# PE's loop body of two tiles, with transposes from one of eight slots by nested branches

### What is the reference?

```python
B = embeddings.shape[0]
interactions = jnp.einsum('bfd,bgd->bfg', embeddings, embeddings)
flat_interactions = interactions[:, _TRIU_I, _TRIU_J]     # 351 pairs, f < g
flat_embeddings = embeddings.reshape(B, -1)
return jnp.concatenate([flat_embeddings, flat_interactions], axis=1)
```

### What does the change do?

PE's loop body holds two tiles in place of four, and a third loop, over `h`, runs it twice. The slot of the transposes is chosen by two nested branches, on `p` and `h`, so each block of transposes is written four times in place of two. The counts waited for get a term in `h`. The other engines' programs are the same.

```diff
-            def transpose_next(slot, m, g, r, i):
+            def transpose_slot(slot, m, g, r, before):
                 if g == 0:
                     pe.wait_ge(x_loaded[slot], 16 if slot == 0 else 16 * r + 16)
                 elif slot == 1:
                     pe.wait_ge(tile1_half, 16)
                 for u in (2 * g, 2 * g + 1):
-                    transpose_unit(slot, u, units + pass_fill(m, u), i)
+                    transpose_unit(slot, u, units + pass_fill(m, u), before)
+
+            def transpose_next(m, g, r, p, h):
+                before = fills * (r * 2 + p) + (12 if m == 0 and g == 0 else 8) * h
+                with pe.If(p == 0):
+                    with pe.If(h == 0):
+                        transpose_slot(m + 1, m, g, r, before)
+                    with pe.Else():
+                        transpose_slot(m + 3, m, g, r, before)
+                with pe.Else():
+                    with pe.If(h == 0):
+                        transpose_slot(m + 5, m, g, r, before)
+                    with pe.Else():
+                        if m == 0:
+                            transpose_slot(m + 7, m, g, r, before)
+                        else:
+                            with pe.If(r == 0):
+                                transpose_slot(0, m, g, r, before)
...
             with pe.Fori(0, rounds) as r:
                 with pe.Fori(0, 2) as p:
-                    i = r * 2 + p
-                    for m in range(SUPER):
-                        for g in range(gram_units):
-                            with pe.If(p == 0):
-                                transpose_next(m + 1, m, g, r, i)
-                            with pe.Else():
-                                if m + 1 < SUPER:
-                                    transpose_next(SUPER + m + 1, m, g, r, i)
-                                else:
-                                    with pe.If(r == 0):
-                                        transpose_next(0, m, g, r, i)
-                            if m == 0 and g == 0:
-                                with pe.If(i == 0):
+                    with pe.Fori(0, SUPER // 2) as h:
+                        i = r * 2 + p
+                        for m in range(2):
+                            for g in range(gram_units):
+                                transpose_next(m, g, r, p, h)
+                                if m == 0 and g == 0:
+                                    with pe.If(h == 0):
+                                        with pe.If(i == 0):
...
+                                        with pe.Else():
+                                            turn(units + 2, fills * i, SUPER * i)
+                                gram_products(m, g, i, h)
```

More of the change, by code:

```diff
@@ L182, in _, with wait_slot_free, transpose_unit @@
         def _(pe):
-            def wait_slot_free(fill, i=0):
-                pe.wait_ge(tr_copied[fill % 2], fills * i + 2 * (fill // 2))
-            def transpose_unit(slot, u, fill, i=0):
+            def wait_slot_free(fill, before=0):
+                pe.wait_ge(tr_copied[fill % 2], before + 2 * (fill // 2))
+            def transpose_unit(slot, u, fill, before=0):
                 if fill >= 2:
-                    wait_slot_free(fill, i)
+                    wait_slot_free(fill, before)
                 for half, (f0, f1) in enumerate(halves(u)):
@@ L202, in transpose_next, with gram_products @@
                 for u in (2 * g, 2 * g + 1):
-                    transpose_unit(slot, u, units + pass_fill(m, u), i)
-            def gram_products(m, g, i):
+                    transpose_unit(slot, u, units + pass_fill(m, u), before)
[15 more added lines that the diff above has]
+                                transpose_slot(0, m, g, r, before)
+            def gram_products(m, g, i, h):
                 if g == 0:
@@ L209, in gram_products @@
                         fill = (units + pass_fill(m - 1, u)) if m > 0 else u
-                        pe.wait_ge(tr_copied[fill % 2], fills * i + 2 * (fill // 2 + 1))
-                pe.wait_ge(gram_copied[g], SUPER * i + m + 1)
+                        pe.wait_ge(tr_copied[fill % 2], fills * i + (8 if m > 0 else 12) * h + 2 * (fill // 2 + 1))
+                pe.wait_ge(gram_copied[g], SUPER * i + 2 * h + m + 1)
                 for q in range(gram_unit):
                     b0 = (g * gram_unit + q) * GROUP
-                    for h in range(GROUP // HALF):
-                        two = xT[m % 2][:, b0 + HALF * h:b0 + HALF * (h + 1), :]
-                        last = nc.tensor.matmul(gram_ps[g][HALF_ROW * h:HALF_ROW * h + half_rows, q, 0:half_cols],
+                    for n in range(GROUP // HALF):
+                        two = xT[m][:, b0 + HALF * n:b0 + HALF * (n + 1), :]
+                        last = nc.tensor.matmul(gram_ps[g][HALF_ROW * n:HALF_ROW * n + half_rows, q, 0:half_cols],
                                                 two.rearrange("p b f -> p (b f)")[:, 1:HALF * feats],
@@ L219, in gram_products, with turn @@
                 last.then_inc(gram_filled, 1)
-            def turn(first_fill, i, s, last=False):
+            def turn(first_fill, before, copied_tiles, final=False):
                 for g in range(gram_units):
-                    if last and g == gram_units - 1:
+                    if final and g == gram_units - 1:
                         pe.wait_ge(last_copied, 2)
-                        continue
-                    pe.wait_ge(gram_copied[g], SUPER * s + SUPER + 1)
+                    else:
+                        pe.wait_ge(gram_copied[g], copied_tiles + 1)
                 for u in range(units):
                     fill = first_fill + u
-                    wait_slot_free(fill, i)
+                    wait_slot_free(fill, before)
                     for f in range(turn_cut[u], turn_cut[u + 1]):
@@ L241, in _ @@
                 with pe.Fori(0, 2) as p:
-                    i = r * 2 + p
-                    for m in range(SUPER):
-                        for g in range(gram_units):
-                            with pe.If(p == 0):
-                                transpose_next(m + 1, m, g, r, i)
-                            with pe.Else():
-                                if m + 1 < SUPER:
-                                    transpose_next(SUPER + m + 1, m, g, r, i)
-                                else:
-                                    with pe.If(r == 0):
-                                        transpose_next(0, m, g, r, i)
-                            if m == 0 and g == 0:
-                                with pe.If(i == 0):
[L256 to L261, removed]
+                    with pe.Fori(0, SUPER // 2) as h:
[6 more added lines that the diff above has]
+                                        with pe.If(i == 0):
+                                            for s in range(2):
+                                                pe.sem_inc(tr_copied[s], 2 * units // 2)
+                                        with pe.Else():
+                                            turn(units + 2, fills * i, SUPER * i)
+                                gram_products(m, g, i, h)
+            turn(turn_fill(supers - 1, 0), 0, SUPER * supers, final=True)
         def run_copies(eng, copy, me):
```

### Where does the old version spend its time?

The page is one execution under the profiler, slowest core; times in us unless marked ns, Lnnn a source line. Parts: engine busy times, 40 slices in busy tenths (PEclk is TensorE's granted clock), DMA queues, the critical chain, the costliest instruction groups (busy, mean ns, idle before and its releaser), DMA issues.

```text
span 147.5 us, 5826 instructions
## 1 busy us (share of the span) xinstructions
PE 124.9 (85%) x2584; PEld 115.3 (78%) x2584; DVE 74.3 (50%) x179; ACT 69.7 (47%) x152; POOL 8.2 (6%) x18
## 2 busy tenths in 40 slices
PE   0899594967587999999998999999998999999640
PEld 0898594956576899989997899999987999999540
DVE  4144634327163646656563663746556566563540
ACT  3153370633353715565647337375565265644420
POOL 3000000000000033000000060000000400000000
PEclk9999999999999999999999999999999999999998
DMA  5999999999999999999999999999999999999965
GB/s 143 398 436 440 417 424 417 432 431 357 427 424 427 409 430 418 424 426 436 424 416 431 420 420 424 414 436 420 435 420 427 420 416 389 417 410 420 431 265 199
DMA packets 6633, 59.63 MB, mean 404 GB/s; under 512 B 961, under 2 KB 1497, under 8 KB 2784
## 3 DMA queue, kind: packets, MB, share of 16 engines
q1 hardware_dynamic: 5712, 57.34, 93.4%
q0 software_dynamic: 912, 2.16, 3.9%
HBM read 28.31 MB, written 31.19 MB: 403 GB/s over the span
## 4 chain that ended last, share of the span: by engine, by line
PE 81%; issue 7%; ACT 3%; DVE 3%; DMA 2%; DVEq 0%
PE gram_ps L216 38%; PE tr_ps L192 35%; PE tr_ps L232 8%; DMA tile_x<-in_x_dram 2%; DVE pairs L316 2%; ACT gram L299 1%; ACT xT L270 1%; ACT gram L294 1%; DVE gram L282 0%; ACT gram L278 0%; DVEq L47 0%; DVEq L309 0%
## 5 line engine op out<-in xcount | busy, mean ns | idle before, releaser
L192 PE MATMUL tr_ps<-ident,tile_x 128*128 128x128 f32 x432 | 56.8, 285 | 9.1 <-issue 4.5
L216 PE MATMUL gram_ps<-xT 128*53 128x52 f32 x2048 | 57.9, 214 | 5.6 <-issue 5.5
L216 PEld LDWEIGHTS gram_ps<-xT 128*53 128x53 f32 x2048 | 53.5, 129 | 11.2 <-issue 10.8
L192 PEld LDWEIGHTS tr_ps<-ident,tile_x 128*128 128x128 f32 x432 | 49.3, 146 | 11.4 <-issue 9.9
L270 ACT COPY xT<-tr_ps 128x512 f32<-128x512 f32 x64 | 39.3, 640 | 38.6 <-PE tr_ps L192 38.0
L270 DVE COPY xT<-tr_ps 128x384 f32<-128x384 f32 x64 | 34.6, 558 | 37.5 <-PE tr_ps L192 35.0
L294 DVE COPY gram<-gram_ps 117x416 f32<-117x416 f32 x16 | 9.5, 592 | 22.3 <-PE gram_ps L216 22.3
L299 DVE COPY gram<-gram_ps 26x416 f32<-26x416 f32 x32 | 18.7, 584 | 0.8
L294 ACT COPY gram<-gram_ps 117x416 f32<-117x416 f32 x15 | 7.6, 505 | 22.0 <-PE gram_ps L216 22.0
L232 PE MATMUL tr_ps<-ident,gram 117*128 117x117 f32 x104 | 14.0, 285 | 2.5 <-DVE gram L282 1.3
L232 PEld LDWEIGHTS tr_ps<-ident,gram 117*128 117x128 f32 x104 | 12.6, 207 | 4.0 <-DVE pairs L316 1.5
(11 more groups left out here) (5 smaller groups left out, 0.6 us busy)
## 6 DMA issues: line engine op xcount, KB each, us to landing
out_dram<-tile_x SPq DMA_DIRECT2D x16, 1728.0 KB, 34.4
tile_x<-in_x_dram SPq DMA_DIRECT2D x14, 1728.0 KB, 18.4
out_dram<-pairs POOLq DMA_DIRECT2D x3, 658.1 KB, 12.3
tile_x<-in_x_dram SPq DMA_DIRECT2D x3, 448.0 KB, 4.2
tile_x<-in_x_dram SPq DMA_DIRECT2D x1, 896.0 KB, 7.5
tile_x<-in_x_dram SPq DMA_DIRECT2D x1, 832.0 KB, 9.0
out_dram<-pairs SPq DMA_DIRECT2D x1, 702.0 KB, 4.3
tile_x<-in_x_dram SPq DMA_DIRECT2D x1, 384.0 KB, 5.7
```

What stands on the lines that cost most here:

```text
L192: last = nc.tensor.transpose(tr_ps[fill % 2][:, half, f - f0, :], tile_x[slot][:, f, :], ident[:])
L216: last = nc.tensor.matmul(gram_ps[g][HALF_ROW * h:HALF_ROW * h + half_rows, q, 0:half_cols], two.rearrange("p b f -> p (b f)")[:, 1:HALF * ...
```

### How long did it take before?

| what | us |
|---|---|
| median of 3 runs (149.6 to 150.93) | 150.38 |
| the profiled execution | 149.34 |
| its span | 147.5 |
| PE busy in the span | 124.9 (85%) |
| DVE busy | 74.3 (50%) |
| ACT busy | 69.7 (47%) |

### What did the forecast say?

PE was taken to bound the kernel, with the DMA engines close behind. From 150.4 us, 0.4 less for code gaps and 1.6 more for jumps back gave 151.6, rounded down to 151.4 us, range 148.6 to 154.8.

### What happened to the run time?

Run time went up by 2.3%.

The changed kernel takes 153.5 us (median of 6 runs, 152.55 to 154.34) against 150.03 us: a ratio of 1.0234, 95% interval 1.0196 to 1.0273. It is 3.5 us slower, where 151.4 us was forecast and 148.6 to 154.8 was the range. The profiled execution took 153.77 us with a span of 152.0 us.

The account below looks back on a forecast made before the run.

Parts of the forecast that it names:

- the DMA engines close behind: DMA share is 1.01 from 48 to 140 us, so little more than 2 us could be won however fast PE became.
- code met for the first time arrives at a pace: First-pass PE issue gaps, read as new code arriving some 6.6 us apart; shorter code gains only 0.4 us.
- three gaps in place of five: First pass: code shrinks from about 807 matmuls to 551, leaving three places in the body where new code is met.
- the third piece: New PE code in the first pass, due near 31.6 us in either kernel, putting the first turn at 46.7 for 47.07 us.
- four new jumps back: Jumps of the new loop with no turn behind them: about 4 x 0.64 = 2.6 us, 1.6 after what PE's queue hides.
- the branches over up to three written copies: Longer jumps past the transpose copies not chosen, counted at nothing because the existing jumps were free.
- its strongest rival: Each gap a fetch begun on arrival: two of about 1.7 us go, jumps hide, about 148.0 us; no separate chance given.

### Why was the prediction wrong?

The main cause of the 3.5 us: behind a gram block PE's sequencer has nearly no reserve, and the change put more loop ends and branches just there, a third loop and a second level of branches that chooses the slot. A gram block's 64 instructions pass in 1.71 us; that little is queued when it ends is inferred from this, as no run shows the queue. From the first turn (the 26 transposes behind each four tiles) to the last this cost 4.4 us, 93.43 us for 89.07. The proof is a pair of kernels that differ from the kernel before by the same three small branches and from each other in their place alone: ahead of each transpose block, that is behind a gram block, they gave 168.67 us, and ahead of each gram block 153.34 us, with 0.2 us lost between the first three turns. And with the three loops kept but the choice of the slot and the waits for loads left out, the stretch took 89.07 us again.

Point by point:

- The prediction said that PE bounds the kernel, with the DMA engines close behind: right, and perhaps closer than it said. In the kernel with three loops and no choice of a slot PE began its last turn 4.5 us earlier than in the kernel before, and it still took 152.08 us, its last store waiting 11.6 us behind others.
- It said that code met for the first time arrives at a pace, and that three gaps in place of five gain only 0.4 us: the first pass, up to the first turn, was 0.3 us shorter. Gaps ended at 18.40, 24.76 and 30.04 us, 6.4 and 5.3 us apart. That the number fits is in part luck, as errors cancelled: the third piece came 1.5 us sooner than the 31.6 us forecast, half clock behind the gaps took 1.5 us back, which the prediction had no term for, and the way from the last gram block to the first turn grew by 0.4 us (2.72 for 2.30). The two traces differ by 4.1 us without their starts, the medians by 3.5. The Trainium skill, Runtime: NRT & Kernel Launch, Instruction fetch mechanics, says that PE's code is fetched in blocks of 16 KiB by a queue of the sequencer's own. The packets agree: 6 with 0.10 MB before, 4 with 0.07 MB after. It also says that a taken branch out of a window of two blocks stalls for a fetch; here the packets are what one loading of the program takes, and with the loop body turned round the inner loop's jump back shows 0 us.
- It said that four new jumps back cost 0.64 us each, less a part that is hidden, 1.6 us in all: about right for this term alone. Three show 0.63, 0.50 and 0.67 us, 1.8 in all, and the one in the first pass, behind a gram block at half speed, 0.10. But the cost is no property of the jump. Without the slot branches behind them the same jumps showed nothing, and with the body turned round, so that they follow transposes, nothing either.
- The step that failed: it put the branches over up to three written copies at nothing, "the jumps of now being free". They were free as they fitted into the reserve. With a second branch there is little of it left, and what follows shows. Behind the first turn the prediction's sum had 1.6 us and the trace has 4.4, so 2.8 were missing. The outer loops' existing jumps grew by 1.0 us: the second and third turn started 3.00 and 2.74 us after the gram block ahead of them, for 2.42 and 2.30, and without the choice of a slot 2.58 and 2.29. The branches over the skipped transposes at the end show 0.53 + 0.14 us for 0.18 (0.5 us), the choices of a slot show gaps of up to 0.15 us (0.3 us in all), the new jumps 0.2 us more than the 1.6. The rest, some 0.7 us, is blocks that begin with nothing queued and take about 0.06 us longer (1.63 for 1.57).
- It named as its strongest rival that two code gaps would simply go and the jumps hide, about 148.0 us: neither happened. The gaps kept a pace, and the gain stayed at 0.3 us.

How large the reserve is: one small branch behind each gram block gave gaps of 0 to 0.15 us, three gave 0.40 to 0.64 us, so the two further ones cost between 0.2 and 0.3 us each and the first next to nothing. The Trainium skill, Advanced Engine Details and Errata, Control Flow Timing, has a compare-and-branch at about 108 ns and a plain branch at about 51 ns; an estimate of one of each is 0.16 us, and the trace, which decides here, has the 0.2 to 0.3. The same page's Engine Queue Depths gives TensorE 64 entries. No run here shows the depth itself; that the reserve runs out behind quick instructions and not behind long ones agrees with a queue of fixed length.

Why the kernel with the loop body turned round, whose inner jumps are free, is still 0.9% behind the kernel before can be read in part. Its first pass is 0.8 us shorter in spite of blocks at half speed, so that is not it; from the first turn to the last it loses 2.7 us. Of these 1.2 stand behind the turns, where the outer loops jump, 0.4 at the skipped transposes and 0.4 at choices of a slot; the rest is mostly blocks that begin with nothing queued. Why the jumps behind a turn, which is transposes too, are not hidden is open, and no run took any of these away alone. Nor was the half clock removed by itself; its 1.5 us is read from the trace.

### What carries over to other kernels?

A branch or a loop end that shows no gap is not free, as these runs read: it fits into what the engine still has queued, and the next one may not. Put the sequencer's work behind the slowest instructions of a loop body, never behind its quickest. Price shorter code by when its last new piece arrives, not by the gaps that disappear, and look for a fall of the granted clock behind those gaps (here two blocks took 1.5 us more).

### What did the runs show of the hardware?

- The cost of control instructions on PE is not proportional to their number. One small branch behind each gram block, 23 of them between the first turn and the last, made this stretch 2.2 us longer, three each made it 14.1 us longer. Three on the other side of the transposes made it 1.9 us longer, 1.7 of it at the end, where gram blocks follow each other.
- New code of PE arrived about every 5 to 7 us while the DMA engines were full (share 1.0): gaps ended 6.9, 6.3, 6.8 and 6.5 us apart before, 6.4 and 5.3 us after. How soon PE gets through a first pass depends on it.
- A loop nest of three levels in place of two took PE the same 89.07 us between the turns when no slot was chosen and no load waited for.
- Behind gaps of 1.9 to 3.2 us in PE's first pass four of the kernels show half clock, for some 3 us each time and once for 7. The profiled run of the kernel before, with five gaps of 1.1 to 2.4 us, kept its clock, and so did that of the kernel with three branches behind each gram block.
